# Two residual convolution layers in f32: the product with w1 in float32r from a split y, and PSUM as a ring of four bank pairs

### Which function is being tuned?

```python
# layer 0
y   = conv3x3(x, conv_w)                                   # 16 -> 16 channels
h   = relu(einsum('bchw,kc->bkhw', y, w1) + b1)            # 16 -> 128
x   = x + einsum('bkhw,ck->bchw', h, w2) + b2              # 128 -> 16
# layer 1
out = conv3x3(relu(conv3x3(x, w1) + b1), w2) + b2 + x
```

### What was edited?

- The product with w1 runs in float32r. y is split on the way out of PSUM: ACT writes `ya`, y rounded to float32r, DVE writes `y_low` = y - `ya`, ACT copies `ya` to `yb`, and eight DMAs per half block put `y_low` into one half of the 32 partitions of each quadrant, the odd half in `ya` and the even half in `yb`. So one matmul of 32 rows sums 16 channels of the high and 16 of the low part. w1 is split too (`mix1_hi`, `mix1_lo`), so a set of `hidden` is 8 float32r matmuls where it was 4 of f32.
- PSUM is one ring of eight banks in four pairs. A round has eight segments (update 0 and 1; conv1 half; conv2 half; conv0 half; update 2 and 3; conv2 half; conv0 half; conv1 half), each in one pair and each followed by one set of `hidden` in the next two pairs. Each has its own waits for the pair to be emptied.
- `hid` is a ring of 5 tiles instead of 8. conv1 of k = 1 of a block runs a round later.
- Rows have no pads: the centre tap of a convolution is first and writes all 512 columns, the side taps write 255 of each 256.
- The relu of c1 is on ACT alone, two instructions of 128x1024 a round; `out_sb` is written by two DVE instructions of 128x1024 a round instead of four of 128x512. Loads of x and xr and the store are cut in two halves each.

```diff
+def seg_pair(i):
+    return (1 - i) % 4
...
-        mix1 = sbuf("mix1", [P, 2, HIDDEN])
+        conv0 = sbuf("conv0", [P, 2, 3, QUAD])
+        conv1 = sbuf("conv1", [P, 2, 3, QUAD])
+        conv2 = sbuf("conv2", [P, 2, 3, QUAD])
+        mix1_raw = sbuf("mix1_raw", [P, HIDDEN])
+        mix1_hi = sbuf("mix1_hi", [P, HIDDEN], f32r)
+        mix1_lo = sbuf("mix1_lo", [P, HIDDEN], f32r)
...
-        y_sb = sbuf("y_sb", [P, STRIPES, COLS])
-        hid = [sbuf(f"hid{i}", [P, DUOS, COLS]) for i in range(2 * STRIPES)]
-        x1_sb = [sbuf(f"x1_sb{i}", [P, STRIPES, SIDE * WP]) for i in range(RING)]
-        x1_turned = [sbuf(f"x1_turned{i}", [P, STRIPES, SIDE * WP]) for i in range(2)]
-        c1_sb = [sbuf(f"c1_sb{i}", [P, STRIPES, SIDE * WP]) for i in range(2)]
-        c1_turned = [sbuf(f"c1_turned{i}", [P, STRIPES, SIDE * WP]) for i in range(2)]
+        ya = sbuf("ya", [P, STRIPES, COLS], f32r)
+        yb = sbuf("yb", [P, STRIPES, COLS], f32r)
+        y_low = sbuf("y_low", [P, STRIPES, COLS], f32r)
+        hid = [sbuf(f"hid{i}", [P, DUOS, COLS]) for i in range(HID_RING)]
...
-        even = psum("even")
-        odd = psum("odd")
+        banks = ctx.enter_context(nc.psum_tensor("banks", [P, 8, COLS], f32))
...
+            def copy_low(q):
+                slots = slice(2 * q, 2 * q + 2)
+                for c in range(4):
+                    first, second = slice(QUAD * c, QUAD * c + CH), slice(QUAD * c + CH, QUAD * (c + 1))
+                    sp.dma_start(ya[second, slots, :].bitcast(f32), y_low[first, slots, :].bitcast(f32)).then_inc(y_copied[q], 16)
+                    sp.dma_start(yb[first, slots, :].bitcast(f32), y_low[second, slots, :].bitcast(f32)).then_inc(y_copied[q], 16)
...
+            def conv(into, weights, at, tile, slot, rows, step):
+                tap = TAPS[step]
+                to, src = wide(into), wide(tile[:, slot, :])[rows]
+                w = (slice(1, W), slice(0, W), slice(0, W - 1))[tap]
+                r = (slice(0, W - 1), slice(0, W), slice(1, W))[tap]
+                return nc.tensor.matmul(to[:, :, w], weights[rows, at, tap, :], src[:, :, r],
+                                        start=(step == 0), stop=(step == 2))
+            def bank(pair, at, c):
+                return banks[QUAD * c:QUAD * (c + 1), 2 * pair + at, :]
+            def conv0_(q, pair):
+                for step in range(3):
+                    for c in range(4):
+                        for k in range(2):
+                            last = conv(bank(pair, k, c), conv0, 0, x_sb[q], c, slice(HALF * k, HALF * (k + 1)), step)
+                last.then_inc(conv0_done, 1)
...
-            def hidden(bank, j, row):
-                for c in range(DUOS):
-                    rows = slice(QUAD * c, QUAD * (c + 1))
-                    last = nc.tensor.matmul(bank[:, c, :], mix1[rows, row, :], y_sb[rows, j, :], start=True, stop=True)
-                last.then_inc(h_done, 1)
...
+            def before_segment(n, i):
+                if hids(8 * n + i - 5) > 0:
+                    pe.wait_ge(relu_dve, hids(8 * n + i - 5))
+                if 8 * n + i - 6 >= HIDS:
+                    emptied(n, i - 4)
+                    emptied(n - 1, i)
+            def hidden(n, i, slot_ready):
+                m = 8 * n + i - 4
+                if not 0 <= m < HIDS:
+                    return
+                b, j, row = m // 8, m % 8 // 2, m % 2
+                if slot_ready:
+                    pe.wait_ge(y_copied[j // 2], Y_COPIES * (b + 1))
+                emptied(n, i - 1)
+                if m > 0:
+                    pe.wait_ge(relu_act, m)
+                if n == 0 and m > 2 or n == 1 and i == 1:
+                    pe.wait_ge(relu_dve, m - 2)
+                pair = seg_pair(i)
+                tile = (ya, yb)[row]
+                for weights in (mix1_hi, mix1_lo):
+                    for c in range(DUOS):
+                        rows = slice(QUAD * c, QUAD * (c + 1))
+                        last = nc.tensor.matmul(banks[:, 2 * ((pair + 1 + c // 2) % 4) + c % 2, :], weights[rows, :],
+                                                tile[rows, j, :], start=(weights is mix1_hi), stop=(weights is mix1_lo))
+                last.then_inc(h_done, 1)
             def step(n):
+                if exists(n - 1):
+                    before_segment(n, 1)
+                    update(n - 1, 0, seg_pair(1))
+                    update(n - 1, 1, seg_pair(1))
+                hidden(n, 1, False)
+                if exists(n - 2):
+                    before_segment(n, 2)
+                    conv1_(n - 2, 1, seg_pair(2))
+                hidden(n, 2, False)
+                if exists(n - 3):
+                    before_segment(n, 3)
+                    if exists(n - 2):
+                        pe.wait_ge(c1_copied[0], C1_COPIES * (n - 1))
+                    conv2_(n - 3, 1, seg_pair(3))
+                hidden(n, 3, False)
                 if exists(n):
+                    before_segment(n, 4)
+                    pe.wait_ge(x_loaded[1], 16 * n + 16)
+                    conv0_(1, seg_pair(4))
+                hidden(n, 4, True)
+                if exists(n - 1):
+                    before_segment(n, 5)
+                    update(n - 1, 2, seg_pair(5))
+                    update(n - 1, 3, seg_pair(5))
+                hidden(n, 5, False)
+                if exists(n - 2):
+                    before_segment(n, 6)
+                    pe.wait_ge(c1_copied[1], C1_COPIES * (n - 1))
+                    conv2_(n - 2, 0, seg_pair(6))
+                hidden(n, 6, False)
+                if exists(n + 1):
+                    before_segment(n, 7)
+                    pe.wait_ge(x_loaded[0], 16 * (n + 1) + 16)
+                    conv0_(0, seg_pair(7))
+                hidden(n, 7, False)
+                if exists(n - 1):
+                    before_segment(n, 8)
+                    for q in range(2):
+                        pe.wait_ge(x1_copied[q], X1_COPIES * n)
+                    conv1_(n - 1, 0, seg_pair(8))
+                hidden(n, 8, True)
...
+            def high(n, q, pair):
+                act.wait_ge(conv0_done, 2 * n + q + 1)
+                nc.scalar.copy(ya[:, 2 * q:2 * q + 2, :], banks[:, 2 * pair:2 * pair + 2, :]).then_inc(y_hi, 1)
+            def high_b(n, q):
+                act.wait_ge(y_hi, 2 * n + q + 1)
+                nc.scalar.copy(yb[:, 2 * q:2 * q + 2, :], ya[:, 2 * q:2 * q + 2, :].bitcast(f32)).then_inc(y_hi_b, 1)
+            def relu_c1(n, k, pair):
+                act.wait_ge(conv1_done, 2 * n + k + 1)
+                nc.scalar.activation(c1_sb[n % 2][:, 2 * k:2 * k + 2, :], banks[:, 2 * pair:2 * pair + 2, :], ACT.Relu,
+                                     bias=c1_bias_at[:, bass.ds(2 * n + k, 1)]).then_inc(c1_ready, 1)
...
+            def low(n, q, pair):
+                dve.wait_ge(y_hi, 2 * n + q + 1)
+                nc.vector.tensor_tensor(y_low[:, 2 * q:2 * q + 2, :], banks[:, 2 * pair:2 * pair + 2, :],
+                                        ya[:, 2 * q:2 * q + 2, :].bitcast(f32), ALU.subtract).then_inc(y_lo, 1)
...
+    mix1 = np.tile(w1.T, (8, 1))
```

More of the change, by code:

```diff
@@ L9 @@
 COLS = SIDE * W
-WP = W + 2
 P = 128
 QUAD = 32
+HALF = 2 * QUAD
 STRIPES = 4
@@ L18, with exists, hids, sbuf @@
 BLOCKS = PER_STRIPE * PITCH // ROWS
-TAPS = 3
-HALF = 2 * QUAD
-RING = 3
+TAPS = (1, 0, 2)
+HIDS = 8 * BLOCKS
+HID_RING = 5
+X1_RING = 3
 LAG = 3
-COPIES = 12
 NEVER = -3.0e38
 assert PER_STRIPE * PITCH % ROWS == 0
+def exists(n):
+    return 0 <= n < BLOCKS
+def hids(n):
+    return min(max(n, 0), HIDS)
+def seg_pair(i):
+    return (1 - i) % 4
 def build_program(nc, xs, xr, conv0_w, conv1_w, conv2_w, mix1_w, mix2_w, mix1_b, x1_b, c1_b, out_b,
                   x1_mask, c1_mask, out):
-    f32 = mybir.dt.float32
+    f32, f32r = mybir.dt.float32, mybir.dt.float32r
     ALU, ACT = mybir.AluOpType, mybir.ActivationFunctionType
     with ExitStack() as ctx:
[L33 to L37, removed]
+        def sbuf(name, shape, dtype=f32):
+            return ctx.enter_context(nc.sbuf_tensor(name, shape, dtype))
         def sem(name):
             return ctx.enter_context(nc.semaphore(name))
-        conv0 = sbuf("conv0", [P, 2, TAPS, QUAD])
-        conv1 = sbuf("conv1", [P, 2, TAPS, QUAD])
-        conv2 = sbuf("conv2", [P, 2, TAPS, QUAD])
-        mix1 = sbuf("mix1", [P, 2, HIDDEN])
+        conv0 = sbuf("conv0", [P, 2, 3, QUAD])
[4 more added lines that the diff above has]
+        mix1_lo = sbuf("mix1_lo", [P, HIDDEN], f32r)
         mix2 = sbuf("mix2", [P, 2, QUAD])
@@ L86, in build_program @@
         x1_ready = sem("x1_ready")
-        x1_copied = sem("x1_copied")
+        x1_copied = [sem(f"x1_copied{q}") for q in range(2)]
         conv1_done = sem("conv1_done")
-        c1_act = sem("c1_act")
-        c1_dve = sem("c1_dve")
-        c1_copied = sem("c1_copied")
+        c1_ready = sem("c1_ready")
+        c1_copied = [sem(f"c1_copied{k}") for k in range(2)]
```

(258 more changed lines are left out.)

189 lines of the change are left out of this document (44 added, 145 removed).

### What does the profiler show before the change?

How to read it: one execution, slowest core, us unless ns; L and a number is a source line. 1 busy time by engine, 2 the same in 40 slices (tenths; PEclk the granted TensorE clock), 3 DMA queues, 4 the chain that set the end, 5 groups by cost and what they waited for, 6 DMA issues and landing times.

```text
span 4265.9 us, 116801 instructions
## 1 busy us (share of the span) xinstructions
PE 4200.6 (98%) x53664; PEld 1166.6 (27%) x53664; DVE 2407.4 (56%) x2453; ACT 1445.8 (34%) x1420; POOL 747.5 (18%) x271
## 2 busy tenths in 40 slices
PE   6999999999999999999999999999999999999997
PEld 1222222222222222222222222222222222222222
DVE  3555555555555555555555555555555555555553
ACT  2333333333333333333333333333333333333331
POOL 2111121121112112111211211111121112112111
PEclk8999999999999999999999999999999999999998
DMA  4666666666666666666666666666666666666664
GB/s 134 192 187 207 194 194 199 196 200 190 204 195 194 203 192 199 190 204 195 193 200 195 199 192 204 196 193 201 194 198 189 205 195 195 203 191 199 193 203 123
DMA packets 206407, 824.24 MB, mean 193 GB/s; under 512 B 56544, under 2 KB 57312, under 8 KB 156384
## 3 DMA queue, kind: packets, MB, share of 16 engines
q1 hardware_dynamic: 205920, 816.77, 62.1%
HBM read 408.64 MB, written 135.27 MB: 127 GB/s over the span
## 4 chain that ended last, share of the span: by engine, by line
PE 98%; DVE 1%; SPq 1%; POOL 0%; DMA 0%; issue 0%; ACT 0%; DVEq 0%; ACTq 0%; POOLq 0%
PE odd L214 22%; PE even L201 17%; PE even L179 17%; PE odd L190 16%; PE even L208 13%; PE odd L208 13%; DVE hid L341 0%; DMA x_turned<-x_sb 0%; SPq L120 0%; SPq L119 0%; SPq L121 0%; POOL x_sb L155 0%; DVE out_sb L373 0%; DVE x_sb L346 0%; POOL c_sb L155 0%
## 5 line engine op out<-in xcount | busy, mean ns | idle before, releaser
L161 POOL TENSOR_SCALAR xr_sb<-xr_sb,x_bias_at 128x1024 f32<-128x1024 f32 x258 | 731.2, 2846 | 3456.3 <-DMA xr_sb<-xr 3456.2
L341 DVE TENSOR_SCALAR hid<-odd,mix_bias 128x1024 f32<-128x1024 f32 x516 | 662.3, 1283 | 890.9 <-PE odd L208 890.9
L311 ACT ACTIVATE hid<-even,mix_bias 128x1024 f32<-128x1024 f32 x516 | 575.2, 1115 | 1391.1 <-PE even L208 1391.1
L214 PE MATMUL odd<-hid,mix 128*32 128x512 f32 x8256 | 994.0, 599 | 1.5 <-DVE hid L341 1.5
L311 ACT ACTIVATE hid<-odd,mix_bias 128x1024 f32<-128x1024 f32 x516 | 575.3, 1115 | 1143.6 <-PE odd L208 1143.6
L341 DVE TENSOR_SCALAR hid<-even,mix_bias 128x1024 f32<-128x1024 f32 x516 | 662.5, 1284 | 357.0 <-PE even L208 357.0
L179 PE MATMUL even<-x_sb,conv 64*32 64x512 f32 x12384 | 754.6, 595 | 18.5 <-POOL c_turned L155 17.0
L201 PE MATMUL even<-c_sb,conv 64*32 64x512 f32 x6192 | 750.4, 596 | 13.5 <-DMA c_turned<-c_sb 10.6
L201 PE MATMUL even<-c_turned,conv 64*32 64x512 f32 x6192 | 750.4, 597 | 0.0
L190 PE MATMUL odd<-x_turned,conv 64*32 64x512 f32 x6192 | 718.9, 591 | 6.7 <-DMA x_turned<-x_sb 5.2
L190 PE MATMUL odd<-x_sb,conv 64*32 64x512 f32 x6192 | 718.9, 591 | 0.0
(11 more groups left out here) (16 smaller groups left out, 848.3 us busy)
## 6 DMA issues: line engine op xcount, KB each, us to landing
x_sb<-xs SPq DMA_DIRECT2D x129, 2064.0 KB, 9.6
xr_sb<-xr SPq DMA_DIRECT2D x129, 1024.0 KB, 5.1
out<-out_sb SPq DMA_DIRECT2D x129, 1024.0 KB, 3.9
x_turned<-x_sb SPq DMA_DIRECT2D x516, 129.0 KB, 3.4
x_turned<-x_sb SPq DMA_DIRECT2D x1032, 64.5 KB, 3.3
c_turned<-c_sb SPq DMA_DIRECT2D x516, 129.0 KB, 2.3
c_turned<-c_sb SPq DMA_DIRECT2D x1032, 64.5 KB, 2.0
conv<-conv_w SPq DMA_DIRECT2D x3, 96.0 KB, 2.1
```

The lines of the kernel that those rows point to most:

```text
L161: nc.gpsimd.tensor_scalar(xr_sb[:, k::2, :], xr_sb[:, k::2, :], x1_bias_at[:, 2 * n + k:2 * n + k + 1], None, ALU.add).then_inc(xb_ready, 1)
L214: last = nc.tensor.matmul(odd[QUAD * c:QUAD * (c + 1), j, :], mix2[:, row, :], hid[2 * j + row][:, c, :], start=(row == 0), stop=(row == 1))
L311: nc.scalar.activation(hid[2 * j + row][:, 0:2, :], bank[:, 0:2, :], ACT.Relu, bias=mix1_bias[:, 0:1]).then_inc(relu_act, 1)
L341: nc.vector.tensor_scalar(hid[2 * j + row][:, 2:4, :], bank[:, 2:4, :], mix1_bias[:, 0:1], 0.0, ALU.add, ALU.max).then_inc(relu_dve, 1)
```

### How long did it take before?

| what | value |
|---|---|
| median of 3 executions | 4262.07 us (4261.84 to 4262.34) |
| the profiled execution: time, span | 4267.71 us, 4265.9 us |
| granted clock of TensorE, mean | 0.994 |
| TensorE (PE) busy | 4200.6 us, 98% of the span |
| VectorE (DVE) busy | 2407.4 us, 56% |
| ScalarE (ACT) busy | 1445.8 us, 34% |
| GpSimd (POOL) busy | 747.5 us, 18% |
| one relu of 128x1024 from PSUM: ACT, DVE | 1.115 us, 1.28 us |
| DMA moved | 824.24 MB, mean 193 GB/s |

### What was expected?

TensorE's own round was taken as the bound: 23.4 us of convolutions and updates plus 5.2 to 6.4 us of w1 sets, about 29 us against 32.7, saving some 470 us over 129 rounds; 3800 us, range 3690 to 3990.

### Did it help?

Run time went up by 3.8%.

The kernel after takes 4419.74 us (median; 4410.77 to 4437.96) where the one before takes 4262.2 us: a ratio of 1.0375, 95% interval 1.0342 to 1.0408. It is slower by 158 us; the prediction had it faster by some 460.

A forecast was written before the change was run, and what follows sets the result against it.

The forecast's parts named there:

- TensorE bounds the kernel, so its own round is the time: TensorE holds 98% of the chain of waits and never pauses in a round of about 33 us, so its round length counts.
- TensorE's round falls from 32.7 to about 29 us: On TensorE: 23.4 us of half convolutions and double updates plus eight w1 sets of 5.2 to 6.4 us; saves some 470 us.
- A set of the product with w1: On TensorE: eight float32r matmuls streaming 0.43 us plus a change of 0.22 to 0.4 us, 0.65 to 0.8 us a set.
- The guess of one pass for a float32r matmul in place of four: Product with w1: assumed one pass per float32r matmul where f32 makes four, so eight matmuls stream for 0.43 us.
- The crowded transfers may cost some waits: DMA engines: share of time rises from 0.65 to about 0.85 with the copies of y_low, which may cost some waits.
- VectorE and ScalarE fit: VectorE keeps some 18.5 us of work a round and ScalarE about 16 us; both fit in 29 us.
- the hand-over: Longest hand-over, copy of y then subtraction, about 2.6 us, fits in a set and the segment after it, 3.4 us.
- The strongest way to be slower: Ring waits and crowded DMA queue hold each segment 0.5 us or more, float32r takes two passes: about 4450 us; slower 0.06.

### Why was the prediction wrong?

The change made the kernel slower, 4420 us against 4262 us, because SyncE cannot issue the round's transfers in time. It made 42 DMAs a round out of 27, most of all by 16 small copies of the low part of y, at 0.68 us of SyncE's time each. With the 16 copies issued by GpSimd instead, same bytes, the kernel took 3993 us.

- *TensorE bounds the kernel, so its own round is the time.* True of the kernel before, false after. This is the step that failed: the forecast weighed VectorE, ScalarE and the transfers' bytes against the shorter round and left out the engine that issues the transfers, whose time it put at nothing. Issues in a round, and SyncE's time for each (the span less SyncE's waits, over the number of issues):

| kernel | issues a round by SyncE | us each | us a round | time, us |
|---|---|---|---|---|
| before | 27 | 0.66 | 17.9 | 4262 |
| after | 42 | 0.68 | 28.4 | 4420 |
| after, copies a quarter long | 42 | 0.68 | 28.8 | 4250 |
| after, half of the copies left out | 34 | 0.66 | 22.4 | 3979 |
| after, copies issued by GpSimd | 26 | 0.67 | 17.5 | 3993 |
| after, no copies of y_low | 26 | 0.65 | 16.8 | 3779 |

28.4 us of issuing in the kernel after against 28.9 us of TensorE's round, in a fixed order with 5.8 us of waits on other engines' results in between, leaves no slack, so that the turned rows of x1 and c1 came late: TensorE waited 443 us for them in all, and 172 us with the copies issued by GpSimd. What came late was their issue: from issue to landing the rows of c1 took 4.0 us, and 3.9 with GpSimd issuing the copies, those of x1 2.0 to 2.4 us, and 3.5 to 3.6. Whether another order of the 42 issues on SyncE would have been enough is open.

- *TensorE's round falls from 32.7 to about 29 us.* Right. A set of the product with w1 took 0.67 us for the predicted 0.65 to 0.8 (it was 1.07), a half convolution 2.73, a double update 3.57: 6 x 2.73 + 2 x 3.57 + 8 x 0.67 = 28.9 us. The kernel without the copies of y_low had TensorE in the chain for 96% and took 3779 us, where 3800 was predicted for a round with nothing in its way. The guess of one pass for a float32r matmul in place of four fits: with two passes the eight matmuls would have streamed for the 0.85 us of the four f32 ones, and they took 0.67 us with the change of piece.

- *The crowded transfers may cost some waits.* Named, but priced at next to nothing. The DMA share was forecast at 0.85 and is 0.80 from 1000 to 3000 us. With GpSimd issuing, cutting the copies to a quarter took the time from 3993 to 3796 us: 197 us for the bytes. With SyncE issuing it was 169 us (4420 to 4250), and at either size of the copies the issuing engine weighed more: 427 us with whole copies (4420 to 3993), 454 us with quarter copies (4250 to 3796). The Trainium skill, in "DMA: Bandwidth & Descriptors", section "Issuing engines are not separate DMA queues", says that transfers from all engines run on the same 16 DMA engines and that issuing from several only saves the sequencer's time. These runs agree with both halves: 427 us came from the sequencer's time, and the bytes still cost their 197 us. The Trainium skill calls that time usually small beside the transfer; here it was 0.6 us a DMA against 2.0 us (rows of x1) to 3.5 us (low part of y) from issue to landing of 64 KB, 42 times a round, and the measurement decides.

- *VectorE and ScalarE fit.* Right for their work: 2277.9 and 1888.8 us in the span are 17.7 and 14.6 us a round, for 18.5 and 16 forecast, and in the kernel without copies all of TensorE's waits come to 35 us. But the hand-over was priced only up to the subtraction. The copies of the low part wait for `yb` too, which ScalarE writes behind `ya` and a relu: 3.0 us in the chain (from 2010.60 us), and then eight issues, 5.1 us at 0.63 us each, before anything behind them is issued.

- *The strongest way to be slower* was given as 4450 us, from waits of 0.5 us a segment and two passes of float32r together. That it came near is luck. TensorE's waits were of that size, 528 us over the 8 x 129 segments, but for issues and not only for crowded transfers, and float32r was as fast as hoped. The sum does not come out either: 0.5 us and another 0.43 us for each segment on top of 3800 us give some 4760 us.

- *The clock* was not in the sum. Span less busy time of TensorE is 533 us, against 40 us without the copies, 493 us of the 632 between the two spans; the other 139 us are in the busy time of the same instructions, 3876 against 3737 us, at granted clocks of 0.967 and 0.998. So waiting cost TensorE more than the waits. The other kernels fall in line: the same 53664 matmul records took 3765 us at 0.993 (copies issued by GpSimd), 3782 at 0.989 (half of the copies) and 3862 at 0.969 (quarter copies). That all 139 us are the clock's was read from these rows, not tested apart.

### What carries over to other kernels?

Count the DMAs that an engine issues in a round and multiply by its time per issue from the timeline (0.6 to 0.7 us on SyncE here), as one more engine that has to fit into the new round; the busy times on the profile's page leave it out, and "SPq" in the chain is its only sign there. When a change shortens the round and adds small DMAs, the two meet: here 27 issues in 33 us were harmless and 42 in 29 us were not. Split the issues over engines to win the issuing time back, and then look again at the bytes: they cost 169 us with SyncE as the issuer and 197 us with GpSimd.

### What did the runs show of the hardware?

- A DMA issued on SyncE took 0.59 us of it, next start 0.63 us later, for 16 partitions of 4 KB as for 16 partitions of 1 KB; the loads of 1 MB took 0.42 us (median). Single issues took up to 1.8 us. On GpSimd an issue of the small copies took 0.48 us, and starts were 0.48 us apart.
- A copy of 16 KB landed 3.1 to 3.2 us and one of 64 KB 3.5 us after its issue by SyncE: a quarter of the bytes saved 0.3 to 0.4 us of each. Issued by GpSimd they took 2.3 us and 3.2 to 3.3 us.
- A set of eight float32r matmuls (32 rows to 128, 512 columns, four at a time) took 0.67 us from start to start, one of four f32 matmuls 1.07 us.
- After 2.9 us without matmuls TensorE's granted clock read 0.50, the 1.2 GHz level, in the window from 2126 to 2128 us, and 1.00 again from 2130 us on.
